# One quarter of a fused attention and expert kernel: its opening rewritten on every engine

### Which function is being tuned?

```python
def reference(x, ctx, ssm_kernel, D, w_gate, W1, b1, W2, b2):   # x, ctx: 16 x 128 x 256
    q, k, v = layernorm(x), ctx, ctx                      # 16 heads of 8 rows
    kv = einsum('bhil,bhjl->bijhl', k, v)
    y = causal_convolution(kv, ssm_kernel) + kv * D
    x = x + einsum('bijhl,bhil->bjhl', y, q)
    n = layernorm(x)
    p = softmax(n @ w_gate)                               # 8 experts
    combine = softmax of the 2 largest p, at their places
    for e in range(8):
        out += combine[:, e] * (gelu(n @ W1[e] + b1[e]) @ W2[e] + b2[e])
    return x + out
```

### What was edited?

The low parts of W1 and W2 are no longer subtracted by GpSimd and VectorE. In 8 chunks of 512 columns TensorE multiplies the weight by the identity and adds the rounded weight times the negative identity, and ScalarE copies the sum out of PSUM. In the opening all logits follow each other without convolutions between, two up products stand right behind them in the instruction list of TensorE, and on ScalarE two gelus stand ahead of the router. The selector `pick` is filled in another order on GpSimd and cast by ScalarE. TensorE begins with 24 products of a constant. In every group both exponentials of the router's pair run on ScalarE (Exp) instead of GpSimd (pow), and the second largest is found among the exponentials. The list of the loop is the same but for that. The parts left out of the diff are branches of the old `iteration` that served the opening.

```diff
@@ -139,6 +139,11 @@
         down_ps = m1_ps + ob_ps
         last_ps = y_ps + tr_ps
 
+        def chunks(t):
+            return bass.AP(tensor=t, offset=0, ap=[[CHUNKS * TOK, P], [TOK, CHUNKS], [1, TOK]])
+
+        w_chunks = [(hw[:], chunks(w1h), chunks(w1l)), (hg[:], chunks(w2h), chunks(w2l))]
+
 
         x0_in = sem("x0_in")
...
@@ -200,7 +206,7 @@
         MOMENTS = 5
         PARTS = 4
         LOW_POOL = 4
-        ROUTE_MAX, ROUTE_SECOND, ROUTE_PAIR = 3, 9, 15
+        ROUTE_MAX, ROUTE_SECOND, ROUTE_PAIR, ROUTE_TOP = 3, 9, 12, 16
         ROUTE = 25
 
         def after(eng, s, value):
...
+            def warm():
+
+                pe.wait_ge(fill_ok, 1)
+                for _ in range(WARM):
+                    nc.tensor.matmul(y_ps[1][:, 0:P], ones[:], ones[:], start=True, stop=True)
+
+            def weight_low(w, j):
+
+                pe.wait_ge(high_ok, w + 2)
+                if w == 0:
+                    pe.wait_ge(nident_ok, 1)
+                else:
+                    pe.wait_ge(wl_ok, j + 1)
+                full, high, _ = w_chunks[w]
+                nc.tensor.matmul(down_ps[j][:], ident[:], full[:, j], start=True, stop=False)
+                nc.tensor.matmul(down_ps[j][:], nident[:], high[:, j], start=False, stop=True).then_inc(wl_ps, 1)
+
+            def opening():
+
+                pe.wait_ge(consts, 1)
+                inputs_T(0)
+                for s in range(6):
+                    convolve(0, s, True)
+                weight_low(0, 0)
+                convolve(0, 6, True)
+                weight_low(0, 1)
+                convolve(0, 7, True)
+                weight_low(0, 2)
+                inputs_T(1)
+                weight_low(0, 3)
+                convolve(1, 0)
+                weight_low(1, 0)
+                attention_T(0, True)
+                convolve(1, 1)
+                for j in range(1, CHUNKS):
+                    weight_low(1, j)
+                normed_T(0)
+                convolve(1, 2)
+                pe.wait_ge(high_ok, PARTS)
+                pe.wait_ge(low_ok, 1)
+                logits(0, range(GB))
+                pe.wait_ge(wl_ok, 2 * CHUNKS)
+                up(0, 0)
+                up(0, 1)
+                convolve(1, 3)
+                up(0, 2)
+                up(0, 3)
+                combine_T(0)
+                pe.wait_ge(pick_ok, 1)
+                spread(0, 0)
+                spread(0, 1)
+                convolve(1, 4)
+                convolve(1, 5)
+                pe.wait_ge(low_ok, 2)
+
...
-                    if not prev:
-                        pe.wait_ge(high_ok, PARTS)
-                        pe.wait_ge(low_ok, 1)
...
-                        logits(t, range(1, 2) if prev else range(1, GB))
...
-                    convolve(t + 1, 4, not tail)
-                if tail:
-                    if not prev:
-                        pe.wait_ge(w1l_ok, 1)
-                    up(t, 0)
-                    up(t, 1)
-                    up(t, 2)
-                    combine_T(t)
-                    up(t, 3)
-                    if not prev:
-                        pe.wait_ge(low_ok, PARTS - 1)
-                        pe.wait_ge(pick_ok, 1)
-                    spread(t, 0)
-                    spread(t, 1)
-                if nxt:
-                    convolve(t + 1, 5, not tail)
...
@@ -475,12 +514,11 @@
                 spread(n, E - 1)
                 down(n, range(2, E), True)
 
-            pe.wait_ge(consts, 1)
-            iteration(-1, False, False, True)
-            iteration(0, False, True, True)
+            warm()
+            opening()
             with nc.tensor.Fori(1, G - 1) as t:
-                iteration(t, True, True, True)
-            iteration(G - 1, True, True, False)
+                iteration(t, True)
+            iteration(G - 1, False)
             last_group(G - 1)
 
@@ -539,50 +577,76 @@
 
                 act.wait_ge(route, n * ROUTE + ROUTE_MAX)
                 nc.scalar.activation(lexp[:], lsub[:], ACT.Exp).then_inc(lexp_ok, 1)
-
+                act.wait_ge(route, n * ROUTE + ROUTE_PAIR)
+                nc.scalar.activation(texp[:], tdif[:], ACT.Exp).then_inc(texp_ok, 1)
+
+            def weight_low(w, j):
+
+                act.wait_ge(wl_ps, w * CHUNKS + j + 1)
+                _, _, low = w_chunks[w]
+                nc.scalar.copy(low[:, j], down_ps[j][:]).then_inc(wl_ok, 1)
+
+            def opening():
+
+                act.wait_ge(consts, 1)
+                nc.scalar.mul(nident[:], ident[:], -1.0).then_inc(nident_ok, 1)
+                act.wait_ge(consts, 2)
+                nc.scalar.copy(pickr[:], pick[:]).then_inc(pick_ok, 1)
+                norm1(0)
+                inputs(0, 0)
+                inputs(0, 1)
+                norm1(1)
+                act.wait_ge(w_in, WEIGHTS)
+                for dst, src in ((wgr[:, :, 0], wg_sb[:]), (w1h[:], w1_raw), (w2h[:], w2_raw), (b2r[:], b2_sb[:])):
+                    nc.scalar.copy(dst, src).then_inc(high_ok, 1)
+                for j in range(3):
+                    weight_low(0, j)
+                inputs(1, 0)
+                inputs(1, 1)
+                weight_low(0, 3)
+                for j in range(CHUNKS):
+                    weight_low(1, j)
+                normed(0)
+                gelu(0, 0)
+                gelu(0, 1)
+                router(0)
+                gelu(0, 2)
+                gelu(0, 3)
+                combine(0)
+                high(0, 0)
+                high(0, 1)
+
...
-                if tail:
-                    normed(t)
-                    if not prev:
-                        act.wait_ge(low_ok, PARTS - 1)
-                    router(t)
-                    gelu(t, 0)
-                    gelu(t, 1)
-                    combine(t)
...
             nc.scalar.dma_start(x_sb[:, 0:GB, :], x[0:GB].rearrange("b p l -> p b l")).then_inc(x0_in, 16)
-            norm1(0)
-            inputs(0, 0)
-            inputs(0, 1)
-            norm1(1)
-            act.wait_ge(w_in, WEIGHTS)
-            for dst, src in ((wgr[:, :, 0], wg_sb[:]), (w1h[:], w1_raw), (w2h[:], w2_raw), (b2r[:], b2_sb[:])):
-                nc.scalar.copy(dst, src).then_inc(high_ok, 1)
-            iteration(0, False, True, True)
+            opening()
             with nc.scalar.Fori(1, G - 1) as t:
-                iteration(t, True, True, True)
-            iteration(G - 1, True, True, False)
+                iteration(t, True)
+            iteration(G - 1, False)
             for e in range(4, E):
                 gelu(G - 1, e)
                 high(G - 1, e - 2)
@@ -717,25 +781,24 @@
                 step(nc.vector.reduce_max(first[:], eqr[:], AX))
                 first_of(oh1[:])
 
-                step(nc.vector.scalar_tensor_tensor(rest[:], oh1[:], -3e38, lsub[:], ALU.mult, ALU.add), wait=False)
                 dve.wait_ge(lexp_ok, n + 1)
+                step(nc.vector.scalar_tensor_tensor(rest[:], oh1[:], -3e38, lexp[:], ALU.mult, ALU.add), wait=False)
                 step(nc.vector.reduce_sum(lsum[:], lexp[:], AX))
                 done = step(nc.vector.reduce_max(second[:], rest[:], AX), wait=False)
                 assert done == ROUTE_SECOND
 
                 step(nc.vector.reciprocal(lrec[:], lsum[:]))
+                step(nc.vector.tensor_tensor(raw2[:], second[:], lrec[:], ALU.mult))
+                done = step(nc.vector.tensor_tensor(tdif[:], raw2[:], lrec[:], ALU.subtract), wait=False)
+                assert done == ROUTE_PAIR
                 step(nc.vector.tensor_tensor(eq[:], rest[:], wide(second[:]), ALU.is_equal))
                 step(nc.vector.tensor_tensor(eqr[:], eq[:], rank_sb[:], ALU.mult))
                 step(nc.vector.reduce_max(first[:], eqr[:], AX))
-                dve.wait_ge(exp2_ok, n + 1)
-                step(nc.vector.tensor_tensor(raw2[:], exp2[:], lrec[:], ALU.mult))
-                done = step(nc.vector.tensor_tensor(tdif[:], raw2[:], lrec[:], ALU.subtract), wait=False)
-                assert done == ROUTE_PAIR
                 first_of(oh2[:])
 
             def router_combine(n):
 
-                step = stepper(n, ROUTE_PAIR + 1)
+                step = stepper(n, ROUTE_TOP)
                 dve.wait_ge(texp_ok, n + 1)
                 step(nc.vector.tensor_scalar(tden[:], texp[:], 1.0, None, ALU.add))
                 step(nc.vector.reciprocal(tw[:, :, 0], tden[:]))
...
+            def opening():
+
+                dve.wait_ge(x0_in, 16)
+                norm1(0)
+                add_diagonal(0)
+                dve.wait_ge(x1_in, 16)
+                dve.wait_ge(shift1, 1)
+                norm1(1)
+                add_diagonal(1)
+                add_diagonal(2)
+                attend(0, 0)
+                add_diagonal(3)
+                for s in range(1, 6):
+                    attend(0, s)
+                weight_low(wgr[:, :, 1], wg_sb[:], wgr[:, :, 0], 1)
+                attend(0, 6)
+                attend(0, 7)
+                attend_rest(0)
```

(289 more changed lines are left out.)

117 lines of the change are left out of this document (14 added, 103 removed).

### Where does the old version spend its time?

How to read it: one execution, slowest core, us unless ns; L and a number is a source line. 1 busy time by engine, 2 the same in 40 slices (tenths; PEclk the granted TensorE clock), 3 DMA queues, 4 the chain that set the end, 5 groups by cost and what they waited for, 6 DMA issues and landing times.

```text
span 227.1 us, 3527 instructions
## 1 busy us (share of the span) xinstructions
PE 190.6 (84%) x1056; PEld 156.4 (69%) x1056; DVE 186.6 (82%) x470; ACT 84.6 (37%) x156; POOL 130.4 (57%) x153
## 2 busy tenths in 40 slices
PE   0098667583899889999999699999999689999995
PEld 0065445352777667989878479899786578988885
DVE  5899999899768999997699999995999893445631
ACT  2180703050035357270334373802434427247500
POOL 6886887698464399854434888651557730117100
PEclk9999999958579999999999999999999999999999
DMA  5999110020000200000033000000100000020001
GB/s 201 352 373 359 59 56 14 3 71 0 0 0 0 71 1 3 0 0 15 12 87 121 0 0 0 0 0 23 63 9 0 0 1 22 4 69 3 0 26 66
DMA packets 9964, 11.84 MB, mean 52 GB/s; under 512 B 1120, under 2 KB 8416, under 8 KB 9952
## 3 DMA queue, kind: packets, MB, share of 16 engines
q1 hardware_dynamic: 9424, 11.16, 14.7%
q10 hardware_dynamic: 528, 0.52, 0.7%
HBM read 9.59 MB, written 2.10 MB: 51 GB/s over the span
## 4 chain that ended last, share of the span: by engine, by line
DVE 40%; PE 35%; issue 12%; POOL 4%; ACT 4%; DMA 2%; DVEq 1%; ACTq 0%; POOLq 0%
DVE z L656 9%; DVE z L639 5%; DVE st L609 5%; PE m_ps L272 5%; PE y_ps L297 4%; DVE z L646 4%; PE m_ps L273 4%; PE m_ps L274 4%; DVE hw L762 4%; ACT xn L504 2%; PE y_ps L298 2%; DVE x_sb L676 2%; PE ob_ps L328 2%; DMA x_sb<-x 2%; PE tr_ps L388 2%
## 5 line engine op out<-in xcount | busy, mean ns | idle before, releaser
L297 PE MATMUL y_ps<-kv,toep 128*128 128x320 f32 x128 | 50.9, 482 | 12.0 <-DVE z L646 11.1
L656 DVE TENSOR_TENSOR z<-z 128x512 f32<-128x512 f32 x64 | 51.7, 812 | 0.1
L916 POOL TENSOR_TENSOR kv<-kx 128x640 f32<-128x640 f32 x32 | 40.5, 1270 | 0.0
L923 POOL TENSOR_TENSOR z<-z 128x128 f32<-128x128 f32 x32 | 19.9, 621 | 32.1 <-DVE z L656 32.1
L297 PEld LDWEIGHTS y_ps<-kv,toep 128*128 128x128 f32 x128 | 22.0, 203 | 18.4 <-issue 10.6
L298 PEld LDWEIGHTS y_ps<-kv,toep 128*128 128x128 f32 x128 | 26.1, 204 | 11.6 <-issue 2.4
L531 ACT CAST hh<-hw 128x512 fp32r<-128x512 f32 x32 | 19.6, 628 | 36.1 <-DVE hw L762 36.1
L639 DVE TENSOR_TENSOR z<-y_ps,qx 128x320 f32<-128x320 f32 x64 | 30.7, 480 | 1.5 <-PE y_ps L298 1.3
L298 PE MATMUL y_ps<-kv,toep 128*128 128x160 f32 x128 | 29.6, 315 | 0.0
L525 ACT ACTIVATE hg<-m_ps,b_sb 128x512 f32<-128x512 f32 x32 | 21.9, 698 | 19.8 <-PE m_ps L274 19.6
L762 DVE TENSOR_TENSOR hw<-hg,ob_ps 128x512 f32<-128x512 f32 x32 | 21.1, 679 | 7.6 <-PE ob_ps L328 5.8
(11 more groups left out here) (120 smaller groups left out, 413.8 us busy)
## 6 DMA issues: line engine op xcount, KB each, us to landing
kx<-k SPq DMA_DIRECT2D x8, 384.0 KB, 3.1
toep<-ssm SPq DMA_DIRECT2D x4, 512.0 KB, 8.6
out<-x_sb SPq DMA_DIRECT2D x16, 128.0 KB, 1.7
x_sb<-x SPq DMA_DIRECT2D x1, 1024.0 KB, 12.5
hw<-w SPq DMA_DIRECT2D x2, 512.0 KB, 11.0
hg<-w SPq DMA_DIRECT2D x1, 1024.0 KB, 5.4
x_sb<-x ACTq DMA_DIRECT2D x1, 512.0 KB, 3.9
x_sb<-x SPq DMA_DIRECT2D x1, 512.0 KB, 7.3
```

Of the source, the lines that this page charges most:

```text
L297: nc.tensor.matmul(yp[:, 0:2 * n], toep[:, h, 0:P], k, start=True, stop=False)
L656: nc.vector.tensor_tensor(zz[:, :, 0:n], zz[:, :, 0:n], zz[:, :, n:2 * n], ALU.add).then_inc((fold1, fold2)[k], 1)
L916: nc.gpsimd.tensor_tensor(dst, near, far, ALU.mult).then_inc(kv_ok, 1)
```

### How long did it take before?

| what | value |
|---|---|
| time of the profiled execution; its span | 228.85 us; 227.1 us |
| busy in the span: TensorE, VectorE, GpSimd, ScalarE | 84%, 82%, 57%, 37% |
| mean granted TensorE clock | 0.962 of full |
| chain that ended last: VectorE, TensorE, issue | 40%, 35%, 12% |
| fold on VectorE (L656), mean of 64 | 812 ns |
| two instructions of one head's first product (L297, 320 columns), full clock | 0.70 us |
| load of ScalarE's function table | 1.28 us |

### What did the forecast say?

The prediction took the first quarter, to about 75 us, as bound by a chain of waits mostly through VectorE. It summed 228.75 - 3.5 - 0.3 - 2 - 0.5 - 0.5 to about 222 us, range 218.5 to 225.5.

### Did it help?

The edit saved 2.9% of the run time.

The kernel after took 222.75 us (median of 4 runs, 222.11 to 223.33) against 229.28 us for the kernel before (4 runs, 228.71 to 229.86): a ratio of 0.9711, 95% interval 0.9686 to 0.9736. The span of the profiled execution went from 227.1 to 221.1 us. Executions of a kernel come in a faster and a slower state, and times and ratios here compare those in the faster one.

What follows compares the result with a forecast made beforehand.

Steps and rivals of the forecast that it cites:

- the exponentials in the later groups: Router's exponentials on ScalarE spare a GpSimd round trip of about 0.6 us per later group, mostly behind TensorE: 0.5 us.
- W1's low part on GpSimd: Opening: this 4.69 us subtraction seems to hold a VectorE fold to 4.21 us; removing it should give 3.5 us.
- W2's low part on VectorE: Opening: moving it frees 2.28 us, but the split of x behind it waits for ScalarE anyway; counted 0.3 us.
- The router that starts earlier: Opening: logits end near 53 instead of 62 us, transposed weights at 62 to 64 us; counted 2 us.
- The ScalarE wait itself: Opening: two gelus before the router, table loads of 1.28 us either side; VectorE waits some 4 us for the first exponential.
- The first microseconds: Start of the kernel: fewer selects in the way of the first norm, up to 1 us; 0.5 us in the sum.
- The way to slower: Opening: chunks delay convolutions feeding VectorE by 6 us, gelus hold the router as before; about 231 us, slower given 0.02.

### Why the time was right and its reasons were half wrong

The main cause is work on GpSimd that stood in the way at the wrong moment. In the two passes of the loop, 2.7 of the 6.0 us, this is shown. The router's powers delayed GpSimd's next pairs products until they ran beside VectorE's instructions and held two of them; with the powers still on GpSimd, but issued behind the first of these products, the passes fell from 47.04 and 46.80 us to 45.80 and 45.72. In the opening, 2.9 us, two moves off GpSimd carry the gain: with both low parts of the weights put back it ended 3.2 us later, with W2's alone put back the total stayed the same, so the price is that of W1; with the powers put back it ended 2.1 us later, by estimate about 1 us of it at equal clock. The shares overlap, and no run separates them from TensorE's clock, which between 56 and 66 us was 1.00 in the new opening and 0.50 to 0.52 in the old one.

The forecast was 222 us, within 218.5 to 225.5; 222.75 us came. That it fits so well is in part luck: of the 6.3 us that the sum gave to the opening 2.9 came, and for the 0.5 us that it gave to the exponentials in the later groups the passes alone brought 2.7.

- W1's low part on GpSimd: the size about right, the path only in part shown. I gave it 3.5 us, because the subtraction held a fold of VectorE to 4.21 us. The chain of the kernel before does run through that fold, for 4.13 us, and the fold fell to 0.68 us. With both low parts put back it took 4.07 us again, the opening ended 3.2 us later and the kernel took 226.84 us. But there the fold delayed nothing: VectorE, once it had read the logits, stood still for 5.74 us all the same. The price came by TensorE, which waited 3.77 us for the low part and then ran the first seven of its up products at half clock, so that the router's first exponential came 3.2 us later. What the held fold cost in the old opening is thus read from its chain, and no run isolates it. The Trainium skill, "SBUF — State Buffer", section "Who interferes with whom", says that a VectorE instruction with two SBUF inputs contends with a GpSimd instruction that reads SBUF, that their shared pair of ports is an exclusive lock, and that issue order decides who blocks. The traces agree: with the low parts put back the subtraction, which began first, ends at 55.04 us and the held fold at 55.33, while products that take one operand from PSUM keep their 0.48 us beside GpSimd.

- W2's low part on VectorE: right as far as the runs can tell. I counted 0.3 us of its 2.28, since it lay in a wait for ScalarE. With it alone back on VectorE the ratio to before was 0.9711, that of the change, with an interval of 1.1 us either way.

- The router that starts earlier, 2 us: the places were right, the step behind them wrong. The places were foreseen: logits near 53 us (read at 53.98), a wait of some 4 us for the first exponential (3.79), transposed weights at 62 to 64 us (62.67), a clock that holds (1.00 for 0.52). The step that failed is the one from there to "the opening's end 5 to 6 us earlier". It came 2.9 us earlier. From the transposed weights to the end it is 5.91 us before (69.59 to 75.50) and 9.95 after (62.67 to 72.62). Behind the router now stand an attention step (62.54 to 64.88), a wait of 0.87 us for a convolution that TensorE has behind the spreads, and the 0.71 us of b2's low part, 3.9 us in all; the step and the low part lay ahead of the router before, the wait is new. The router came earlier by work put behind it. With all the new opening but the low parts, the opening ended at 75.84 us, against 75.50 before. Nor was the wait for the exponential filled by that attention step: put into it, the kernel took 226.81 us, as VectorE then waited 4.87 us for the next convolution (part of the loss is a lower clock).

- The ScalarE wait itself: its length was right (some 4 us, 3.79), what fills it only in part. Both gelus are in it, but one table load and not two: that for the gelus ran at 50.99 us, before the logits were read, and that back to the gelus at 60.35 holds nothing on the router's path. In its place stand the up products that the gelus wait for. The Trainium skill, "ScalarE: Activation LUTs", section "What ACT_TABLE_LOAD costs", gives about 1.28 us for the load and about 1.38 for a drain. Here the load takes 1.28 us, and the exponential starts 0.02 us behind it (57.48 to 58.78), so no drain shows and the measurement decides.

- The first microseconds, 0.5 us of a possible 1: nothing in this execution, more than forecast in others. The first norm's moments were ready 1.4 us earlier (7.02 for 8.42). But the first convolution ran at half clock, the sum of the Toeplitz rows at 15.59 us ran for 1.79 us (0.82 before) beside two pairs products on GpSimd, and at 23.91 us VectorE was where it had been at 24.04. In two other kernels with the same start, that with the attention step moved and that with the powers put back, the first convolution ran at full clock and VectorE was there at 22.94 and 22.72 us, 1.1 and 1.3 us earlier than before.

- The exponentials in the later groups, 0.5 us: the term that was too small. I saw a round trip of 0.6 us in each group behind TensorE's work, and not what stood behind it in GpSimd's list. The passes became 1.46 and 1.26 us shorter, all at a granted clock of 1.00. With the exponentials alone moved, in the old opening, each took 45.7 us (47.04 and 46.80 before; 227.47 us in all, a ratio of 0.9898). With the powers kept on GpSimd but issued behind the next pairs product they took 45.80 and 45.72 us (227.35 us). So the round trip was hidden, as I had it, and the displaced pairs products were the price: the first held `oh2w` at 1.13 instead of 0.19 us, the one behind it a fold at 1.34 instead of 0.68.

- The way to slower, chunks that delay the convolutions by 6 us: it did not come. The split of x came 1.5 us later behind the chunks, but the router's logits were read 7.9 us earlier all the same (53.98 for 61.89).

Open is the 0.4 us by which the rest behind the passes is shorter (57.4 for 57.8): with the powers put back in the new opening it was 57.8 again, but with the exponentials alone moved, in the old opening, it was 57.8 too. With the powers put back the kernel lost more than the passes (a ratio of 0.9946, the opening 2.1 us longer), so the shares of the opening and of the exponentials depend on each other.

### What carries over to other kernels?

Before costing an instruction that leaves an engine, look at what stands behind it in that engine's list and where that will now run: here a small wait of GpSimd cost little by itself and 1.3 us a pass by where it put the next long product. Look for instructions of VectorE with two SBUF inputs that take much longer than their group's others, and see which GpSimd instruction ends just before they do; changing the order on GpSimd can be as good as moving the work away. Then look whether anything waits for the held instruction: a fold held to 4 us cost nothing where its engine had to stand still behind it anyway. And a stage that comes 7 us earlier has gained nothing yet: count what was put behind it up to a mark that both kernels share.

### What did the runs show that was not expected?

- A 32-element instruction of VectorE took 1.13 us when it started 0.20 us behind a pairs product of GpSimd, and 0.19 us otherwise; reordering GpSimd's list alone brought it back to 0.19.

- TensorE's clock fell in a stretch in which its records show it busy throughout. Windows of the kernel with the moved attention step (stretch, length, busy, granted clock):

```profile
52.00:54.00 2.00, 2.00 (x14) 1.00 0.03 8
54.00:56.00 2.00, 2.00 (x6) 0.53 0.00 0
```

The kernel after has the same instructions of TensorE up to there and kept 1.00 between 52 and 60 us. In the kernel with the powers put back, again with the same instructions, the clock fell to 0.50 between 54 and 56 us, also at 2.00 us busy. Four runs of the kernel with the moved step had spans of 222.8 to 225.6 us, at mean granted clocks of 0.991 to 0.976, the shortest at the highest. So part of its distance to the kernel after is the clock's, but its best run, at 224.54 us, is still slower than the slowest of the kernel after, 223.33 us.

- The 24 products at the start gave the first convolution the full clock in some executions and not in others. Timeline of the kernel after, and the last line from the kernel with the moved attention step, which starts alike:

```profile
1.09 7.20 PE L402 MATMUL y_ps<-ones 128*128 128x128 f32 x48 [1.09 <-POOL ones L1014]
...
9.75 2.01 PE L288 MATMUL tr_ps<-ident,xn 128*128 128x128 f32 x8 [1.46 <-ACT xn L542]
...
11.56 1.28 PE L303 MATMUL y_ps<-kv,toep 128*128 128x320 f32 x2
...
11.28 0.70 PE L303 MATMUL y_ps<-kv,toep 128*128 128x320 f32 x2
```

In the kernel after the products end at 8.29 us, the transposes begin at 9.75 and wait for ScalarE's norm between them, and the first convolution's two instructions take 1.28 us, as before (1.27), where 0.70 is the time at full clock. In three other traced executions with the same products, those with the attention step moved, with both low parts back and with the powers back, TensorE stood still for at most 0.83 us between them and the transposes, and the first convolution took 0.70 us. Which of the two an execution gets, no run here controls.
